# A four-layer graph network on one core: run sums and bias rows read from PSUM, run masks formed once

**Trace summary.** The page is one execution under the profiler, slowest core; times in us unless marked ns, Lnnn a source line. Parts: engine busy times, 40 slices in busy tenths (PEclk is TensorE's granted clock), DMA queues, the critical chain, the costliest instruction groups (busy, mean ns, idle before and its releaser), DMA issues. The chain is left out here.

```text
span 2409.2 us, 24865 instructions
## 1 busy us (share of the span) xinstructions
PE 1300.1 (54%) x5938; PEld 806.8 (33%) x5938; DVE 1533.4 (64%) x3306; ACT 777.8 (32%) x1610; POOL 1397.2 (58%) x1383
## 2 busy tenths in 40 slices
PE   2333333332766758888388677751999355555000
PEld 1332333321444434444155545430444132233000
DVE  3766676667676757777567578767898855555000
ACT  1232222221565645666122355540333011111000
POOL 5777777772777747777000477750000477777776
PEclk9566556556888889999699899985999677777555
DMA  5433433342222223333011244430010111100000
GB/s 180 129 100 101 115 116 90 110 115 70 60 76 68 77 67 102 101 102 97 20 44 50 85 131 129 133 103 19 30 38 34 32 26 26 26 22 19 22 22 20
DMA packets 120838, 174.99 MB, mean 73 GB/s; under 512 B 36432, under 2 KB 42788, under 8 KB 120772
## 3 DMA queue, kind: packets, MB, share of 16 engines
q1 hardware_dynamic: 75268, 130.08, 15.9%
q0 software_dynamic: 43904, 43.81, 9.3%
q10 hardware_dynamic: 1600, 0.33, 0.1%
HBM read 88.59 MB, written 86.74 MB: 73 GB/s over the span
## 5 line engine op out<-in xcount | busy, mean ns | idle before, releaser
L497 POOL DMA_INDIRECT GA<-table,look_i x588 | 596.9, 1015 | 427.0 <-PEq L1600 183.5
L1753 POOL DMA_INDIRECT XS<-table,look_i x196 | 193.4, 986 | 342.3 <-SPq L1748 282.9
L503 PE MATMUL P<-ident,GA 128*128 128x128 f32 x400 | 78.8, 330 | 340.3 <-DMA GB<-in_x,dst_i 271.4
L288 POOL DMA_INDIRECT GA<-in_x,src_i x196 | 202.2, 1031 | 85.3 <-issue 64.3
L288 POOL DMA_INDIRECT GB<-in_x,dst_i x196 | 208.7, 1065 | 59.8 <-issue 59.8
L1759 POOL DMA_INDIRECT out_x<-XS,seg_i x196 | 192.9, 984 | 62.4 <-issue 62.4
L570 ACT ACTIVATE work<-P 128x512 f32<-128x512 f32 x100 | 59.4, 594 | 417.6 <-PE P L536 326.0
L536 PE MATMUL P<-center,work 128*128 128x128 f32 x600 | 110.5, 341 | 130.8 <-DVE work L1809 123.6
L503 PEld LDWEIGHTS P<-ident,GA 128*128 128x128 f32 x400 | 52.7, 166 | 361.4 <-issue 262.6
L646 PE MATMUL P<-center,work 128*128 128x128 f32 x880 | 138.8, 306 | 62.2 <-ACT work L689 32.3
L646 PEld LDWEIGHTS P<-center,work 128*128 128x128 f32 x880 | 120.0, 210 | 126.6 <-issue 61.0
(11 more groups left out here) (365 smaller groups left out, 3447.3 us busy)
## 6 DMA issues: line engine op xcount, KB each, us to landing
table<-work SPq DMA_DIRECT2D x175, 256.0 KB, 2.3
XN<-in_x SPq DMA_DIRECT2D x98, 256.0 KB, 2.8
out_x<-work SPq DMA_DIRECT2D x85, 256.0 KB, 2.4
GA<-table,look_i POOLq DMA_INDIRECT x588
XN<-in_src_pad SPq DMA_DIRECT2D x13, 512.0 KB, 5.4
cols<-in_dst_halo SPq DMA_DIRECT2D x50, 128.5 KB, 4.8
table<-XN SPq DMA_DIRECT2D x1, 6400.0 KB
src_wide<-in_src_pad SPq DMA_DIRECT2D x12, 512.0 KB, 5.1
```

What stands on the lines that cost most here:

```text
L288: pool.indirect_dma_start(buf[:, s % 2, j * D:(j + 1) * D], None, a["x"], bass.IndirectOffsetOnAxis(ap=look[:, s * 8 + j:s * 8 + j + 1], a ...
L497: pool.indirect_dma_start(GA[:, par, j * D:(j + 1) * D], None, table_k, bass.IndirectOffsetOnAxis(ap=look[:, s * 8 + j:s * 8 + j + 1], axis=0)
L503: ins = pe.transpose(dst[:, q * 128:(q + 1) * 128], src[:, q * 128:(q + 1) * 128], ident[:, :])
L1753: pool.indirect_dma_start(XS[:, s * HW + j * D:s * HW + (j + 1) * D], None, table[3], bass.IndirectOffsetOnAxis(ap=look_i[:, s * 8 + j:s * ...
```

**Starting point.**

| what | value |
|---|---|
| median of three runs | 2402.7 us (2401.75 to 2412.96) |
| the profiled execution's own time | 2410.96 us |
| its span in the trace | 2409.2 us |
| mean granted TensorE clock | 0.782 of full speed |
| busy over the span: PE / DVE / ACT / POOL | 54% / 64% / 32% / 58% |
| gathers of stage a, first to last start | 5.8 to 557.3 us |
| gathers of L497 (stage c and two later stages), first to last start | 599.7 to 1608.8 us |

**Computes.**

```python
h_src, h_dst = h[src], h[dst]
scale = norm(h_src) * norm(h_dst) + 1e-06
gate = exp(clip(relu((h_src * h_dst / scale) @ proj_cosim).sum(-1, keepdims=True), -5.0, 5.0))
src_diff = segment_sum(h_src - h_dst, dst)
h_diff = segment_sum(src_diff[src] * gate, dst)
out = relu(h_diff @ W_ffn.T + b_ffn)
x = layernorm(x + out)           # three more layers follow
```

**Modification.** Stage a: TensorE forms the difference of the ends in a PSUM bank, as ident x XS minus ident x XD, and the scan reads it there. The two masks of every tile are no longer compared by VectorE in stage a: the setup compares them once for all edges in a layout of 128 x 200, writes them to DRAM as bytes and spreads them by DMA over the partitions of `SAME` and `MORE`. The bias is added, squared and normalised in the PSUM bank in which the matmul left it, so that the next dense matmul of this buffer set waits for `out_ready` and not for `y0`. Stage c: the gated sums stay in their PSUM bank for the scan, and the node rows get their bias in theirs. The zero fill of `table[0]` (6.4 MB) is issued by ScalarE at the start of stage a and awaited at its end; before, the setup issued and awaited it.

```diff
 # setup
-                sp.wait_ge(S("fill"), 1)
-                sp.dma_start(table[0][EP:2 * EP, :]..., XN[:, 0:1, :]...).then_inc(S("init"), 16)
-                sp.wait_ge(S("init"), 16)
+                sp.wait_ge(S("masks"), 1)
+                for i in range(2):
+                    sp.dma_start(mask_d[i, :].rearrange("(p c) -> p c", p=128), mask_rows[i]).then_inc(S("mask_rows"), 16)
+                sp.wait_ge(S("mask_rows"), 32)
+                for i, t in enumerate((SAME, MORE)):
+                    for h in range(2):
+                        sp.dma_start(t[64 * h:64 * h + 64, :], mask_d[i, h * CHAIN:(h + 1) * CHAIN].rearrange("(o c) -> o c", o=1)
+                                     .to_broadcast([64, CHAIN])).then_inc(S("mask_tiles"), 16)
+                sp.wait_ge(S("mask_tiles"), 64)
 ...
                 dve.wait_ge(S("loaded"), 1)
+                for i, t in enumerate((row_same, row_ends)):
+                    link(dve.tensor_tensor(mask_rows[i], t[:, 0:RC].bitcast(I32), row_neg[:, :].bitcast(I32), A.is_equal))
+                dve.nop().then_inc(S("masks"), 1)
+                link(dve.tensor_scalar(minus[:, :], ident[:, :], -1.0, None, A.mult))
 # stage a
-                    dense = dense_pe(pe, T, par, k, 2)
+                    dense = dense_pe(pe, T, par, k, 2, "out_ready")
                     yield next(dense)
+                    pe.wait_ge(T("sum_s"), k)
+                    pe.matmul(ends_bank(par, 0), ident[:, :], at(XS, s), start=True, stop=False)
+                    pe.matmul(ends_bank(par, 0), minus[:, :], at(XD, s), start=False, stop=True).then_inc(T("v"), 1)
                     for _ in dense:
                         pass
 ...
+                act.dma_start(table[0][EP:2 * EP, :]..., zeros...).then_inc(SA("init"), 16)
 ...
-                    act.activation(W[par][1], W[par][2], ACT.Square).then_inc(T("sq2"), 1)
+                    act.activation(W[par][1], BN[par][2], ACT.Square).then_inc(T("sq2"), 1)
 ...
-                    dve.wait_ge(T("cols"), k * 32)
-                    dve.tensor_tensor(at(SAME, s), cols[:, par, 1:HW + 1], cols[:, par, 0:HW], A.is_equal)
-                    dve.tensor_tensor(at(MORE, s), cols[:, par, 1:HW + 1], cols[:, par, 2:HW + 2], A.is_equal).then_inc(T("mask"), 1)
-                    dve.tensor_tensor(V, at(XS, s), at(XD, s), A.subtract).then_inc(T("v"), 1)
                     dve.wait_ge(T("v"), k)
-                    seg_scan(dve, SA, s, par, k, V, at(SAME, s))
+                    seg_scan(dve, SA, s, par, k, ends_bank(par, 0), at(SAME, s))
 ...
-                    biased(dve, T, par, k)
+                    biased(dve, T, par, k, BN[par][2])
 ...
-                    dve.tensor_tensor(rows(W[par][5]), rows(W[par][2]), per_row(sm(par, 5)), A.mult).then_inc(T("out_ready"), 1)
+                    dve.tensor_tensor(rows(W[par][5]), rows(BN[par][2]), per_row(sm(par, 5)), A.mult).then_inc(T("out_ready"), 1)
 # stage c
-                    V = W[par][8]
+                    V = P[4 * par][:, :]
 ...
-                    dve.tensor_tensor(V, P[4 * par][:, :], W[par][2], A.mult).then_inc(T("v"), 1)
+                    dve.tensor_tensor(V, V, W[par][2], A.mult).then_inc(T("v"), 1)
 ...   # node rows: NB is P[7], NV lies in SBUF
-                    dve.tensor_tensor(rows(NV), rows(NB), per_row(sm(par, 4)), A.mult).then_inc(T("node_y0"), 1)
+                    dve.tensor_tensor(rows(NB), rows(NB), per_row(sm(par, 4)), A.mult).then_inc(T("node_y0"), 1)
 ...
-                    dve.tensor_tensor(rows(NV), rows(NV), bias_row..., A.add).then_inc(T("node_y"), 1)
+                    dve.tensor_tensor(rows(NB), rows(NB), bias_row..., A.add).then_inc(T("node_y"), 1)
 ...
-                    dve.tensor_tensor(rows(NV), rows(NV), per_row(sm(par, 6)), A.mult).then_inc(T("node_out"), 1)
+                    dve.tensor_tensor(rows(NV), rows(NB), per_row(sm(par, 6)), A.mult).then_inc(T("node_out"), 1)
```

More of the change, by code:

```diff
@@ L186, in build @@
         logit1_d = dram("logit1_d", [2, EP])
+        mask_d = dram("mask_d", [2, EP], U8)
         weight1_d = dram("weight1_d", [PARTS, EP], BF16)
@@ L209, in build @@
         first_dst = sb("first_dst", [128, 1])
-        cols = sb("cols", [128, 2, HW + 2], I32)
+        cols = sb("cols", [128, 2, HW], I32)
         src_wide = sb("src_wide", [128, SE], I32)
@@ L220, in build @@
         swap = sb("swap", [128, 1])
+        minus = sb("minus", [128, 128])
         stat = sb("stat", [128, 8, NS])
@@ L303, in build @@
         src_le = t_i[:, :].bitcast(F32)
+        zeros = cols[:, 0, 0:HW].bitcast(F32)
+        row_ends = work[:, 3500:3500 + RC].bitcast(I32)
+        mask_rows = [work[:, 3800 + 64 * i:3800 + 64 * i + RC // 4].bitcast(U8) for i in range(2)]
         with nc.Block() as block:
@@ L330, in _ @@
                         ld(Wmn[:, k, h * 64:h * 64 + 64], a[f"wm{k + 1}"])
-                for t, name in [(row_same, "row_prev"), (row_neg, "row_dst"), (row_more, "row_next")]:
-                    ld(t[:, :].bitcast(I32), a[name].rearrange("(p c) -> p c", p=128))
+                for t, name in [(row_same, "row_prev"), (row_neg, "row_dst"), (row_more, "row_next"), (row_ends.bitcast(F32), "row_ends")]:
+                    ld(t[:, 0:RC].bitcast(I32), a[name].rearrange("(p c) -> p c", p=128))
                 ld(in_order, a["in_order"].rearrange("(p c) -> p c", p=128))
@@ L341, in _ @@
                 sp.sem_inc(S("loaded"), 1)
-                sp.wait_ge(S("fill"), 1)
-                sp.dma_start(table[0][EP:2 * EP, :].rearrange("(s p j) f -> p s (j f)", p=128, j=8),
-                             XN[:, 0:1, :].to_broadcast([128, NS, HW])).then_inc(S("init"), 16)
-                sp.wait_ge(S("init"), 16)
+                sp.wait_ge(S("masks"), 1)
[7 more added lines that the diff above has]
+                sp.wait_ge(S("mask_tiles"), 64)
             @block.gpsimd
@@ L351, in _ @@
                           channel_multiplier=8).then_inc(S("iota"), 1)
-                pool.memset(XN[:, 0, :], 0.0).then_inc(S("fill"), 1)
+                pool.memset(zeros, 0.0).then_inc(S("fill"), 1)
                 for buf in (GA, GB):
@@ L355, in _ @@
                 pool.wait_ge(S("pads"), 2)
+                pool.wait_ge(S("fill"), 1)
                 pool.wait_ge(S("index_ready"), 1)
@@ L636, in double_root, with dense_pe @@
             act.activation(sm(par, dst), sm(par, src), ACT.Sqrt, scale=(1.0 + EPS) / D, bias=eps_2).then_inc(T(name), 1)
-        def dense_pe(pe, T, par, k, b):
+        def dense_pe(pe, T, par, k, b, free="y0"):
             VT = W[par][0]
@@ L642, in dense_pe @@
             if not (isinstance(k, int) and k == 1):
-                pe.wait_ge(T("y0"), k - 1)
+                pe.wait_ge(T(free), k - 1)
             for w, p in ((center, BN[par][1]), (chain, BN[par][2])):
@@ L657, in dense_sum, with biased @@
             dve.tensor_reduce(sm(par, 0), rows(W[par][1]), AX, A.add).then_inc(T("ss1"), 1)
-        def biased(dve, T, par, k):
-            Y = W[par][2]
+        def biased(dve, T, par, k, Y=None):
+            Y = W[par][2] if Y is None else Y
             dve.tensor_tensor(rows(Y), rows(BN[par][2]), per_row(sm(par, 2)), A.mult).then_inc(T("y0"), 1)
@@ L952, in _ @@
             def _(act):
+                act.dma_start(table[0][EP:2 * EP, :].rearrange("(s p j) f -> p s (j f)", p=128, j=8),
+                              zeros.rearrange("p (o c) -> p o c", o=1).to_broadcast([128, NS, HW])).then_inc(SA("init"), 16)
                 def edge(T, s, par, k):
@@ L990, in _ @@
                 for par in range(2):
-                    dve.sem_inc(SA(f"cols_free{par}"), 1)
                     dve.sem_inc(SA(f"src_free{par}"), 1)
                 def edge(T, s, par, k):
-                    V = W[par][8]
-                    yield 0
-                    dve.wait_ge(T("cols"), k * 32)
-                    dve.tensor_tensor(at(SAME, s), cols[:, par, 1:HW + 1], cols[:, par, 0:HW], A.is_equal)
-                    dve.tensor_tensor(at(MORE, s), cols[:, par, 1:HW + 1], cols[:, par, 2:HW + 2], A.is_equal).then_inc(T("mask"), 1)
                     yield 2
-                    dve.wait_ge(T("mask"), k)
-                    dve.sem_inc(T("cols_free"), 1)
-                    dve.wait_ge(T("ends"), k)
-                    dve.tensor_tensor(V, at(XS, s), at(XD, s), A.subtract).then_inc(T("v"), 1)
                     dve.wait_ge(T("v"), k)
-                    seg_scan(dve, SA, s, par, k, V, at(SAME, s))
+                    seg_scan(dve, SA, s, par, k, ends_bank(par, 0), at(SAME, s))
                 def norms(T, s, par, k):
@@ L1052, in _ @@
                 storing(sp, SA)
[L1054 to L1060, removed]
                 def edge(T, s, par, k):
@@ L1075, in dense @@
                     sp.dma_start(rows_of(table[3], s * SE + EP), W[par][5]).then_inc(T("out_stored"), 16)
-                pipelined(sp, SA, load, edge, dense)
+                pipelined(sp, SA, None, edge, dense)
                 all_stored(sp, SA)
```

(13 more changed lines are left out.)

**Forecast.** The prediction took GpSimd's chain of indirect gathers to set the end of stages a and c. It summed 2402.7 - 36 - 8 + 3 + 4 = 2365.7 us, 8 times in 10 between 2352 and 2384.

**Effect.** New time over old: 0.9894, so faster.

The changed kernel takes 2382.49 us (median of four runs, 2374.92 to 2383.39) against 2405.59 us of the kernel before in the same comparison: a ratio of 0.9894, with a 95% interval from 0.9875 to 0.9913. That is 23 us less, between about 21 and 30. The profiled execution after took 2383.39 us (span 2381.6 us), the one before 2410.96 us (span 2409.2 us), so the two traces lie 27.6 us apart.

The account below looks back on a forecast made before the run.

Parts of the forecast that it names:

- Stage a's gathers: The 392 gathers of L288, busy 410.9 us against 372.4 at 0.95 us each: 36 of the 38.5 us lost come back.
- Stage c's: The 196 gathers of stage c, 203.3 us against 186.2 at 0.95 us each: 8 of the 17.1 us lost come back.
- The setup and the spread masks: Before stage a: two comparisons, the negated identity and spreading some 3.3 MB of masks make VectorE's setup end later, costing 3 us.
- the start: Run values wait for ScalarE's squares and two matmuls, and the dense matmuls that release the gather buffer stand behind: about 2 us.
- the drain: The same wait for ScalarE's squares and two matmuls, at the end: about 2 us.
- Between the gathers: Between start and drain the wait for squares and matmuls costs none, as a buffer is released well ahead of its next gather.
- the 37 forecast: The lead expected from all terms together: gathers giving 36 and 8 us, less 3 for setup and 4 for start and drain.

**Why the prediction was nearly right.**

The prediction said that GpSimd's chain of gathers sets the end of stages a and c, that VectorE operations with two SBUF inputs lengthen these gathers, and that reading one input from PSUM frees them. That is the main cause of the measured gain. In the kernel before, 99 gathers of stage a began inside such an operation and lost 38.2 us; in the changed kernel none did, and the stage's gathers took 375.8 us instead of 410.9. With 1.4 us of extra VectorE work a tile that reads PSUM, they still took 375.4 us, so it was not the smaller amount of work. The Trainium skill states it for this pair of engines in the page SBUF — State Buffer, section Who interferes with whom: a VectorE instruction with two SBUF inputs contends with a GpSimd instruction that reads SBUF, and one with at most one SBUF input, outside the two-port modes, does not. The kernel before agrees: 38.2 us were lost in the 99 starts inside operations with two SBUF inputs, and 0.1 us in 91 starts inside operations with a PSUM input.

The measured 2382.49 us lies 16 us above the forecast of 2366 and just inside the range, which ended at 2384. Step by step, in the two traces:

- Stage a's gathers were to give 36 us and gave 35.1: the 38.2 us are gone, but the comparison of the sources, which the change leaves as it was, and the reduction ahead of it cost 4.8 us instead of 1.8.
- Stage c's were to give 8 us and gave 12.0 (203.3 to 191.3 us). The gathers that began inside its scans had lost 10.8 us before and lost 0.1 after.
- The setup and the spread masks were to cost 3 us. VectorE's last setup instruction came 1.1 us later, and the spread cost nothing beyond it.
- The difference, now formed on TensorE behind ScalarE's squares, was to cost "about 2 us at the start and 2 us in the drain". The drain was the term that was mis-sized. The wait ahead of the third tile's gathers grew by 3.1 us, the setup's 1.1 among them, so the start is right. The wait from stage a's last gather to stage c's first grew from 41.1 to 47.6 us, by 6.5. Putting the difference back on VectorE alone brought it to 41.5. Two timelines of the last tile show the larger part of it, before and after:

```profile
560.07 1.12 PE L503 MATMUL P<-ident,GA 128*128 128x128 f32 x4 [11.32 <-DMA GB<-in_x,dst_i]
...
563.19 0.69 DVE L1004 TENSOR_TENSOR work<-XS,XD 128x512 f32<-128x512 f32 x1 [5.42 <-ACT XD L959]
...
563.92 1.28 DVE L520 TENSOR_TENSOR_SCAN work<-SAME,work 128x512 f32<-128x512 uint8 x1
```

```profile
532.34 1.12 PE L518 MATMUL P<-ident,GA 128*128 128x128 f32 x4 [9.13 <-DMA GB<-in_x,dst_i]
...
536.64 2.08 PE L943 MATMUL P<-XS,ident 128*128 128x512 f32 x2 [0.98 <-ACT work L982]
538.50 1.91 PE L944 MATMUL P<-XD,minus 128*128 128x512 f32 x2
...
540.46 1.28 DVE L535 TENSOR_TENSOR_SCAN work<-SAME,work,P 128x512 f32<-128x512 uint8 x1 [9.50 <-PE P L944]
```

From TensorE's first transpose to the scan it was 3.85 us and is now 8.12, which is 4.3 of the 6.5 us. The difference waits for ScalarE's squares and then takes two matmul pairs of 2.08 and 1.91 us. The granted clock was 0.50 in that stretch, the lower of the two levels (1.2 GHz), and TensorE had done nothing for 9.13 us ahead of it. With the masks compared per tile again, TensorE had sat idle for 4.06 us there, the same pairs were granted the full clock (1.00, 2.4 GHz), and they took about half as long:

```profile
543.45 1.13 PE L935 MATMUL P<-XS,ident 128*128 128x512 f32 x2 [0.98 <-ACT work L971]
544.41 1.02 PE L936 MATMUL P<-XD,minus 128*128 128x512 f32 x2
```

There the stretch took 6.32 us. Of the rest of the 6.5 us, 1.6 lie ahead of the transpose, which began 3.08 us after the last gather's end instead of 1.48: in the six traces with the difference on TensorE it was 2.09 to 3.57 us, in the two with it on VectorE 1.36 and 1.48. Why is open.

- Between the gathers the prediction allowed no further wait. The short waits ahead of the GA gathers, which the page calls issue, grew from 64.3 to 66.9 us, by 2.6. With that the sum closes: 35.1 - 3.1 - 6.5 - 2.6 is 22.9 us, and stage c's first gather came 22.8 us earlier.
- The prediction had no term for stages that the change doesn't touch. There the two traces part by 7.9 us in the other direction, 6.8 of them around the last round of L497, now L512. The gathers of that round, by line, from 1300 to 1650 us, before and after:

```profile
L497 POOL DMA_INDIRECT GA<-table,look_i x196 | 198.9, 1015 | 243.0 <-PEq L1600 183.5 <-issue 59.5
```

```profile
L512 POOL DMA_INDIRECT GA<-table,look_i x196 | 205.2, 1047 | 242.7 <-PEq L1604 183.3 <-issue 59.5
```

Its code is the same. Six further traces of kernels with this same stage gave 201.3 to 208.6 us. There, too, gathers are held up by scans, bias sums and products with two SBUF inputs, and how much depends on how the starts fall: the scans cost 1.7 us before and 5.5 after, the products 0.2 and 3.5, the bias sums 9.9 and 9.4. Whether the changed stages in front shift this systematically, or whether 198.9 us was a favourable execution, stays open: the kernel before was traced once.

At the start of the round behind stage c the changed kernel was 35.5 us ahead, close to the 37 forecast, and that was partly luck: stage c gave 4.0 us more than forecast and setup and start took 1.9 less, which made up for most of the 4.5 that the drain and the 2.6 that the short waits took on top. Of the 37 us, 27.6 came in the pair of traces, and 23 by the medians, since the profiled execution before (2410.96 us) was slower than its median.

The parts of the change don't add. Undoing the bias rows alone gave the gathers 0.4 us back, undoing the masks alone 7.9, both together 12.6, and undoing the difference alone 10.0. In the kernel before, a gather held to the end of the MORE comparison set the starts of those behind it, so that in 24 of 24 tiles one of them fell into the bias sum as well. This tie was seen in 12 further tiles with masks and bias rows undone together; that the rest of the 35.1 us comes from more such ties was not tried.

**What to carry to other kernels.**

Where GpSimd's gathers bound a stage, look in the timeline for the VectorE operation that runs when a long gather starts, and move one input of that operation to PSUM; 1.4 us of VectorE work a tile that read PSUM cost the gathers nothing here, so taking such work away should gain nothing. Don't price such operations one by one from the old trace: the loss hangs on how starts fall, and one held gather places the next. Count what the detour over TensorE costs at the stage's start and drain, where nothing hides it; here the waits at these two edges were 7.7 us longer with it, against 10.0 us of gather time gained.

**What the hardware showed beyond that.**

The hold goes one way: a gather that starts inside a VectorE operation with two SBUF inputs ends later by what was left of that operation at its start, less about 0.13 us (0.49 lost with 0.62 to go; about 0.19 less for a scan). But a pair of such products that started 0.04 us after a gather ran in its usual 1.41 us, and the gather took 0.94 us. In the kernel before, 57 operations of this kind and 17 scans began while a gather of stage a was running, and took the same 0.68 to 0.69 and 1.28 us as the others. The Trainium skill, SBUF — State Buffer, section SBUF: two separate sides, says that whichever starts first gets the shared ports for the whole instruction. For VectorE's operations the traces agree; for the gather's recorded time they do not, since it did not delay an operation that began within it. What part of its 0.95 us a gather needs the ports for, no run shows.

An operation with a single SBUF tile as input (and one SBUF scalar a partition) can hold a gather up as well: in the changed kernel the comparison of the sources (128 x 1024 int32 to bf16 in 0.74 us) lengthened one that started 0.08 us into it to 1.48 us. Gathers that started in the reduction right ahead of this comparison were held to about the reduction's end (11 starts, 1.4 us lost), those that started in the other reduction were not (7 starts, no loss); why is open.
